# A graph layer with a residual and a layernorm: the first part's ScalarE order, its squares and its projections are rearranged

## The edit

ScalarE squares u for group 4 too, in place of GpSimd. In the loop over the groups it takes the first logarithm and tanh behind groups 13 and 14 instead of 11 and 12; the load of the logarithm's table stays at 11. Ten projections instead of eight come before the product's first unit, and ScalarE's copies of them are placed anew around the second logarithm and the first scalings of L. In the second part ScalarE's three answers are queued at units 5, 6 and 10 instead of 6, 8 and 11.

```diff
-PX_AHEAD = 8
-
-SQUARED_BY_ACT = (5, 6, 7)
+PX_AHEAD = 10
+
+SQUARED_BY_ACT = (4, 5, 6, 7)
...
-LATE_ACT = (6, 8, 11)
+LATE_ACT = (5, 6, 10)
...
-                run(((11, lambda: prepare(ACT.Ln)), (11, take_first_log), (11, lambda: prepare(ACT.Tanh)),
-                     (12, take_first_tanh), (12, lambda: prepare(ACT.Ln))), g)
+                run(((11, lambda: prepare(ACT.Ln)), (13, take_first_log), (13, lambda: prepare(ACT.Tanh)),
+                     (14, take_first_tanh), (14, lambda: prepare(ACT.Ln))), g)
             load_adj(act, 0, FILLED_BY_SP, QUADS_OF_ACT)
-            for g in range(2):
+            for g in range(4):
                 take_px(g)
             take_h_log()
-            for g in range(2, 4):
+            for g in range(4, 6):
                 take_px(g)
             scale_L(0)
-            take_px(4)
+            for g in range(6, 8):
+                take_px(g)
             scale_L(1)
-            for g in range(5, PX_AHEAD):
+            for g in range(8, PX_AHEAD):
                 take_px(g)
```

## What the kernel has to compute

```python
def log_map_zero(y):
    n = _norm(y)
    return jnp.arctanh(jnp.clip(n, 0.0, MAX_TANH)) * y / n
def exp_map_zero(v):
    n = _norm(v)
    return jnp.tanh(n) * v / n
def h_mul(x, W):
    return exp_map_zero(log_map_zero(x) @ W)
h = h_mul(x, embed)
h = h_add(h, embed_bias[None, :])
neigh = exp_map_zero(adj @ log_map_zero(h))
out = h_mul(jnp.concatenate((x, neigh), axis=1), layer)
out = h_add(out, layer_bias[None, :])
result = _layernorm(x + out)
```

## The kernel as it stood

| | |
|---|---|
| median of 3 runs | 929.05 us (927.87 to 929.13) |
| the profiled execution | 927.99 us, span 925.9 us, mean granted TensorE clock 0.986 |
| TensorE (PE) busy | 877.0 us, 95% of the span |
| VectorE (DVE) busy | 773.2 us, 84% |
| GpSimd (POOL) busy | 738.9 us, 80% |
| ScalarE (ACT) busy | 395.5 us, 43% |
| TensorE busy, 25 to 30 us | 0.38 us of 5 |
| TensorE busy, 50 to 80 us | 30.0 us of 30 |
| TensorE busy, 80 to 110 us | 25.29 us of 30 |

### Profiler output for the unedited kernel

The page is one execution under the profiler, slowest core; times in us unless marked ns, Lnnn a source line. Parts: engine busy times, 40 slices in busy tenths (PEclk is TensorE's granted clock), DMA queues, the critical chain, the costliest instruction groups (busy, mean ns, idle before and its releaser), DMA issues.

```text
span 925.9 us, 10179 instructions
## 1 busy us (share of the span) xinstructions
PE 877.0 (95%) x3096; PEld 543.2 (59%) x3096; DVE 773.2 (84%) x1381; ACT 395.5 (43%) x680; POOL 738.9 (80%) x651
## 2 busy tenths in 40 slices
PE   7698999999999999999999999999999999999970
PEld 7654456656666566666666666656666566665540
DVE  4996996499886998699897988698887988798976
ACT  6732444354334543355334543354334443354531
POOL 7880599988898879888888979788887889779740
PEclk9999999999999999999999999999999999999995
DMA  9999999999999999999999999999999999999710
GB/s 197 222 331 346 290 269 329 323 313 345 325 324 322 351 345 329 331 317 353 332 328 320 353 342 332 333 321 351 326 329 319 353 344 331 325 297 327 213 30 17
DMA packets 283909, 282.02 MB, mean 305 GB/s; under 512 B 9936, under 2 KB 281936, under 8 KB 283856
## 3 DMA queue, kind: packets, MB, share of 16 engines
q1 hardware_dynamic: 147056, 140.99, 53.1%
q10 hardware_dynamic: 133920, 132.53, 47.8%
q0 software_dynamic: 2880, 7.87, 2.9%
HBM read 277.15 MB, written 4.19 MB: 304 GB/s over the span
## 4 chain that ended last, share of the span: by engine, by line
PE 82%; DVE 9%; POOL 3%; issue 2%; ACTq 2%; ACT 2%; DMA 0%; SPq 0%; POOLq 0%; DVEq 0%
PE psum L958 45%; PE psum L971 11%; PE psum L970 11%; PE psum L972 11%; DVE a_in L380 2%; PE psum L1018 2%; ACTq L282 2%; POOL a_low L867 1%; PE psum L1019 1%; POOL u_squared L839 1%; PE psum L1006 1%; ACT L L725 0%; DMA x_all<-x 0%; DVE y L563 0%; DVE x_sq L456 0%
## 5 line engine op out<-in xcount | busy, mean ns | idle before, releaser
L867 POOL TENSOR_TENSOR a_low<-a_in,a_high 128x512 fp32r<-128x512 f32 x472 | 590.0, 1279 | 106.6 <-ACT a_high L653 106.2
L380 DVE STREAM_TRANSPOSE a_in<-a_in 128x2048 f32<-128x2048 f32 x256 | 573.2, 2285 | 43.7 <-DMA a_in<-adj 42.1
L958 PE MATMUL psum<-a_in,L 128*128 128x512 f32 x1104 | 515.3, 594 | 5.7 <-DVE a_in L380 5.7
L653 ACT ACTIVATE a_high<-a_in 128x1024 fp32r<-128x1024 f32 x236 | 249.5, 1059 | 405.3 <-PE psum L972 298.5
L958 PEld LDWEIGHTS psum<-a_in,L 128*128 128x128 f32 x1104 | 207.0, 189 | 174.5 <-issue 149.7
L970 PE MATMUL psum<-a_high,L_high 128*128 128x512 f32 x472 | 279.9, 593 | 4.8 <-POOL a_low L867 4.8
L971 PE MATMUL psum<-a_low,L_high 128*128 128x512 f32 x472 | 187.7, 398 | 0.0
L972 PE MATMUL psum<-a_high,L_low 128*128 128x512 f32 x472 | 186.8, 396 | 0.0
L970 PEld LDWEIGHTS psum<-a_high,L_high 128*128 128x128 f32 x472 | 89.2, 189 | 75.0 <-issue 63.9
L971 PEld LDWEIGHTS psum<-a_low,L_high 128*128 128x128 f32 x472 | 89.2, 189 | 65.6 <-issue 55.2
L972 PEld LDWEIGHTS psum<-a_high,L_low 128*128 128x128 f32 x472 | 88.7, 188 | 21.5
(11 more groups left out here) (215 smaller groups left out, 530.3 us busy)
## 6 DMA issues: line engine op xcount, KB each, us to landing
a_in<-adj SPq DMA_DIRECT2D x260, 512.0 KB, 10.9
a_in<-adj ACTq DMA_DIRECT2D x252, 512.0 KB, 12.4
x_rows<-x POOLq DMA_DIRECT2D x32, 128.0 KB, 6.6
x_all<-x SPq DMA_DIRECT2D x28, 128.0 KB, 4.9
out<-y POOLq DMA_DIRECT2D x28, 128.0 KB, 5.8
x_all<-x SPq DMA_DIRECT2D x6, 64.0 KB, 2.4
out<-y SPq DMA_DIRECT2D x6, 64.0 KB, 1.7
x_all<-x ACTq DMA_DIRECT2D x2, 64.0 KB, 2.2
```

The source lines that it names most:

```text
L380: v.transpose(unit, unit).then_inc(unit_turned, 1)
L653: a.activation(a_high[:, h % HIGH_SLOTS, :, :].rearrange("p i (g r) -> p g i r", r=R), a_in[slot][:, :, columns_of(at)].rearrange("p g (i ...
L867: last = g_e.tensor_tensor(a_low[slot][:, :, columns], a_in[slot][:, :, columns], rounded.bitcast(F32), ALU.subtract)
L958: last = t_e.matmul(bank, L[:, UNIT_TILES * w + i, :], a_in[slot][:, :, at + R * i:at + R * (i + 1)], start=begins and i == (SPLIT_TILES i ...
```

## On the chip

The kernel now needs 2.9% more time.

| | median | runs |
|---|---|---|
| kernel before | 929.09 us | 4, 927.87 to 929.80 |
| changed kernel | 955.87 us | 4, 950.12 to 961.31 |

The ratio is 1.0289, 95% interval 1.0228 to 1.0350: slower by about 27 us, and with far more scatter. The profiled execution of the changed kernel took 961.31 us, its span is 959.4 us, its mean granted clock 0.969. In all comparisons here the ratios leave out runs that are more than 1.5% above the fastest run of their kernel; medians count every run.

The account below looks back on a forecast made before the run. TensorE, busy for 95% of the span, was taken to bound the kernel from the product's first unit. Gains of 1.2 + 1.8 + 3.5 = 6.5 us, less half a microsecond, gave 923.0 us, 8 times in 10 between 920.8 and 926.8.

Parts of the forecast that it names:

- the last of the sum: Through the product, loads of adj keep their lead of six slots, so nothing is given back later.
- The product begins 1.2 us earlier.: At the product's start: ten projections done by about 45.9 us, against a first unit at 47.06 before; 1.2 us gained.
- Two projections fewer between the units, 1.8 us.: Among the product's units: two projections of 0.89 us each no longer stand between them; 1.8 us gained.
- The late answers, 3.5 us.: Second part: logarithm and tanh answered at units 5 and 6; 3.5 of TensorE's 4.7 us wait for VectorE's transposes saved.
- The sum, 6.0 us.: Before about 110 us: gains of 1.2, 1.8 and 3.5 us, less half a microsecond for small new waits.
- the start term: At the product's start: 1.2 us from beginning earlier and 1.8 us from two projections fewer between units.
- The way to the other side.: First tanh late, VectorE's chain over 1 us longer, late logarithm blocking adj loads: about 932 us; slower by over 0.2%: 0.05.

## Afterwards

### Why the prediction was wrong

The forecast was 923.0 us, faster by 6 us, with 5% for slower; measured were 955.87 us.

**The step that failed** is the last of the sum: that the loads of adj keep their lead of six buffers, so that nothing is given back later. The main cause of the outcome is that the loads on the two DMA queues fell into a slower regime, which builds up while the queues are never emptied and which no trace leaves again. From about 610 us on they ran at 290 instead of 330 GB/s, at the same DMA share. Making both issuing engines wait once, at step 70 of the product's 128, for the loads under way brought the changed kernel from 955.87 to 920.97 us; seven such waits gave 924.53. The mark of the regime is the time between the first and the last of the 64 landings of a step's four loads. Without such a wait it grows in every kernel; in the trace of the kernel before it goes from 5.5 us at step 28 to 8.9 at step 109. In the changed kernel's trace it was 10.3 us at step 85 and 13.6 at step 93, and behind the one wait it fell from 8.9 to 5.1 us. In the slow regime an issue of a load took 3.4 us instead of 0.4. ScalarE issues half of the loads in order with its other work, so its part of the split adj (`a_high`) came late, then GpSimd's (`a_low`), then TensorE, which waited 24.2 us for `a_low` between 600 and 900 us (4.8 us in the kernel before) and whose granted clock fell to the lower level (0.51) after such a wait. That a late TensorE then frees buffers late and so keeps the regime going is a reading, not shown by a run of its own.

The lead had also been used up long before. In both kernels the last load of steps 14 to 19, some 135 to 165 us into the run, landed only as its transpose began, and the changed kernel, 2.2 us ahead at step 12, was 0.9 us behind at step 14 before it was ahead again by 2.8 us at step 28.

The page of the kernel before had the warning. It moves 282.02 MB at a mean of 305 GB/s and its best slices are at 353, with the DMA share near full in nearly every slice. TensorE "busy 95%" was read as "TensorE bounds", but the loads had hardly any reserve. The trace of the kernel before gives it plainly: from step 48 to step 95 the last load of a step landed less than 1 us before its transpose began in five to eight steps of each block of 16. With two resources this close, the slower regime of the second one decides.

**Point by point.**

- *The product begins 1.2 us earlier.* Wrong: it began 1.9 us later (48.92 against 47.06 us). The projections were to begin 2.5 us sooner, and ScalarE took the first one at 38.74 us against 38.78. I placed the logarithm at about the old time, but the copies of two more groups, behind the load of its table, put it at 29.72 us instead of 28.10, the tanh at 32.38 instead of 30.75, and VectorE's chain hung on both: the first scaling of L began at 45.00 us instead of staying near 42.3. Filling ScalarE's 2.27 us of idle time cost more on the chain than it saved.
- *Two projections fewer between the units, 1.8 us.* True as an amount (0.89 us each), but together with the later start it leaves nothing: -1.9 + 1.8. With only the start changed, step 64 was transposed at 462.6 us; the two traces of the kernel before have 460.0 and 462.9.
- *The late answers, 3.5 us.* Right in mechanism, too small: TensorE's wait for transposes fell from 4.7 to 1.1 us in the changed kernel. With only the second part's answers queued earlier, TensorE was busy 30.00 of 30 us from 80 to 110 us (25.29 before), and step 64 came 5.0 us earlier than in the earlier of those two traces.
- *The sum, 6.0 us.* Measured with seven waits in both kernels it is 3.4 us, near the 2.8 us by which the changed kernel's trace is ahead at step 28. So the local estimate was mis-sized by the start term (3.0 us forecast, -0.1 measured), and the 27 us are not in it at all.
- *The way to the other side.* It named a first tanh taken too late (that came true) and blocked loads, at 932 us. But the blocked loads were looked for among the product's first units, not in the queues at step 87, about 610 us into the run.

**Landings and queues.** The 64 landings of one step were spread over 5.5 us at step 28 of the kernel before and over 14.4 us at step 109 of the changed one. The Trainium skill, "DMA: Bandwidth & Descriptors", section "Why a DMA increments its semaphore by 16 and not by 1", says that the up to 16 DMA engines of one DMA finish independently and that only the full count means landed; the traces agree. With only SyncE's queue active, 25 to 40 us of the kernel before, the DMA engines moved 215 GB/s at full share; with both queues, 65 to 85 us, 348 GB/s. The same page's section "Issuing engines are not separate DMA queues" says that issuing from several engines only saves the sequencer's time. Here the measurement differs, and it decides.

**What stays open.** What it is in the queues that drifts apart is not shown. One reading is that DMA engines work on one queue alone, because the other one's share of that engine has run ahead and is used up. It fits the rates, 215 GB/s for one queue and 348 for two, with 290 between them. But the packet times speak against it: adj's 1 KB packets took 85 ns on average with one queue alone, about two thirds of them 80 ns or more; in the changed kernel from 720 to 840 us they took 63 ns on average, and only 2% of them 80 ns or more. The trace does not say which DMA engine moved a packet. The two queues as wholes stay together: in all eight traces, at nine steps from 28 to 117, the last packet of a step starts on SyncE's queue 0.4 to 1.1 us before it does on ScalarE's.

Nor is it shown why both halves of the change, which have no line in common, were slow in all their runs, while the kernel before mostly got through (12 of 12 runs of the changed kernel and of its two halves took 950 us or more). A head start is not what they share: with only the start changed there was none. At step 85 the spread is hardly wider with them (9.7 to 10.4 us) than in the slow trace of the kernel before (9.4 us), and at step 86 it is 12.6 to 13.5 us against 9.7. The waits kept the slow regime from being reached; that emptying the queues would end it once it is there is not shown. Whether the rate as such is the trigger is untested: a kernel whose ScalarE loads fetch half of their bytes from about 440 us on gave no result.

### What to carry to other kernels

Before adding up what a change gains, compare the bytes per us that the bottleneck engine asks for with the best rate that the loads ever reach in the trace. If they are within some per cent (here 330 of 348 GB/s), a local gain can tip the loads, and scatter between runs of the same kernel (here 926 to 954 us) was the sign of it. A stream of loads that is never empty can drift apart for hundreds of us, as it did here; try letting the issuing engines wait, once or a few times, until all that is under way has landed, at a place where data lies ready for some steps. And an answer on a dependent chain is not moved later to fill an idle slot of the engine that gives it.

### What the runs showed of the hardware

- The rate of two saturated load queues depended on what had gone before. The same loads ran at 338 GB/s (600 to 720 us) after one pause at about 485 us, and at 294 without it.
- One hardware queue alone moved 212 to 215 GB/s at a DMA share of 1.12; both together 348. The queue rows, 25 to 40 us and then 65 to 85 us of the kernel before (packets, MB, share of 16 engines):

```profile
q1 hardware_dynamic: 3231, 3.20, 112.0%
```

```profile
q1 hardware_dynamic: 3487, 3.46, 54.9%
q10 hardware_dynamic: 3489, 3.47, 54.9%
```

- A pause was free where data lay ready: with the single wait, the last load of step 68 had landed 8.0 us ahead of its transpose, and TensorE was busy for 150.00 us of the 150 from 450 to 600 us, with the pause in that stretch. With seven waits the kernel took 3.6 us longer than with one (924.53 against 920.97 us), and TensorE was busy for 119.31 and 119.72 of 120 us in the two later stretches, against 120.00.
